# Attention with ten GpSimd additions and six sums a unit in place of eleven and five, and a later choice of experts

### What does this kernel compute?

```python
q = (x @ qw + qb).reshape(B, S, 16, 32).transpose(0, 2, 1, 3)
k = jnp.repeat((x @ kw + kb).reshape(B, S, 4, 32).transpose(0, 2, 1, 3), 4, axis=1)
v = jnp.repeat((x @ vw + vb).reshape(B, S, 4, 32).transpose(0, 2, 1, 3), 4, axis=1)
attn = jax.nn.softmax(jnp.einsum('bhqd,bhkd->bhqk', q, k) / np.sqrt(32), axis=-1)
out = jnp.einsum('bhqk,bhkd->bhqd', attn, v)
src = x + out.transpose(0, 2, 1, 3).reshape(B, S, D) @ ow + ob
src = _rmsnorm(src, norm1_w)
probs = jax.nn.sigmoid(src_flat @ gate_w)
_, sel = jax.lax.top_k(probs, 2)          # the choice of experts
ranks = jnp.take_along_axis(jnp.cumsum(em, axis=0), flat_sel[:, None], axis=1)[:, 0] - 1
padded = zeros.at[scatter_idx].set(x_rep) # rows sent to their experts
```

### Which lines change?

A unit's last group of tiles (13, 14, 15) becomes two: (13, 14), added by GpSimd, and (15,), summed straight from its exponentials. So kt 3 has two D, the sums of the unit before that are still open. The second logits product with the choice of experts (N) moves from g 2, kt 1 to g 2, kt 11, the ranks (K) to g 3, kt 0, and what follows from them to later places. The last unit sums tiles 13, 14 and 15 one by one, as before.

```diff
@@ -711,23 +711,23 @@
 
 
 
-    BASE = ["ABABBAB", "ABVVBABABA", "BAABBABAV", "VDABBABAABAVAA",
+    BASE = ["ABABBAB", "ABVVBABABA", "BAABBABAV", "VDDABBABAABAVAA",
             "BBAABBA", "BVABABAB", "BABABAB", "VVABABBAB",
             "VBABBAB", "AABABVVABABAA", "BBABAVB", "AADABABBABA",
             "BBAABVDVABA", "ADABABABAB", "ABBABMBAVVA", "ABABABBAD"]
-    EXTRA = {0: {11: "O", 13: "O", 15: "O"}, 1: {1: "O", 10: "R", 11: "R", 12: "R", 13: "R"}, 2: {0: "L", 1: "N", 8: "K"}, 3: {}}
+    EXTRA = {0: {11: "O", 13: "O", 15: "O"}, 1: {1: "O", 10: "R", 11: "R", 12: "R", 13: "R"}, 2: {0: "L", 11: "N"}, 3: {0: "K"}}
     ORDER = [[BASE[kt] + EXTRA[g].get(kt, "") for kt in range(KT)] for g in range(KV)]
-    TURN, V_LATE, D_LATE = 13, 4, 1
-
-    GROUPS = [(0, 1, 2, 3), (4, 5, 6, 7), (8,), (9, 10, 11, 12), (13, 14, 15)]
+    TURN, V_LATE, D_LATE = 13, 4, 2
+
+    GROUPS = [(0, 1, 2, 3), (4, 5, 6, 7), (8,), (9, 10, 11, 12), (13, 14), (15,)]
 
     INVERT_AT, ATT_AT, LOW_AT = {4: (0,), 5: (1,), 6: (2,), 7: (3,)}, 8, 9
     SQUARES_AT = {(0, 12): 0, (0, 14): 1, (1, 0): 2, (1, 2): 3}
     POWER_AT, NORM_AT, SCALE_AT = (1, 2), {(1, 1): (0, 1), (1, 3): (2, 3)}, {(1, 8): (0, 1), (1, 9): (2, 3)}
 
-    WEIGH_AT, RANK_AT, FINISH_AT = (2, 2), (2, 5), (2, 8)
-    EXP_AT, INVERT_1_AT, INVERT_2_AT, SUM_AT = 1, 3, 7, 12
-    SENDS = {(3, 1): 0, (3, 3): 1, (3, 5): 2, (3, 7): 3}
+    WEIGH_AT, RANK_AT, FINISH_AT = (2, 9), (3, 0), (3, 2)
+    EXP_AT, INVERT_1_AT, INVERT_2_AT, SUM_AT = (2, 12), (2, 13), (3, 1), (3, 4)
+    SENDS = {(3, 3): 0, (3, 5): 1, (3, 7): 2, (3, 8): 3}
     LATE_SENDS = {(0, 1): 4, (0, 3): 5, (0, 5): 6, (0, 7): 7}
 
     AK, BK, PK = 3, 3, 7
@@ -749,7 +749,9 @@
     EARLY = NA - A_AT[TURN]
     assert A_AT[KT] == NA and all("M" not in o for o in BASE[:TURN])
     NS = len(GROUPS)
-    assert D_LATE == 1 and min(GROUPS[-1]) >= KT - V_LATE
+
+    LATE_TILES = [t for tiles in GROUPS[-D_LATE:] for t in tiles]
+    assert min(LATE_TILES) >= KT - V_LATE
     ADDS = sorted((tiles[k], n, k) for n, tiles in enumerate(GROUPS) for k in range(1, len(tiles)))
     MULTI = [n for n, tiles in enumerate(GROUPS) if len(tiles) > 1]
     GROUP_OF = {t: n for n, tiles in enumerate(GROUPS) for t in tiles}
@@ -1115,7 +1117,7 @@
             def body(c, first=False, last=False):
                 for g in range(KV):
                     for n in range(len(ADDS)):
-                        if last and g == KV - 1 and ADDS[n][1] == NS - 1:
+                        if last and g == KV - 1 and ADDS[n][0] in LATE_TILES:
                             continue
                         add(unit(c, g), n, first and g == 0)
                         if first:
@@ -1224,7 +1226,7 @@
                         if (g, kt) in SCALE_AT and not first:
                             for t in SCALE_AT[g, kt]:
                                 scale(c - 1, t)
-                        if g == 2 and not first and kt == EXP_AT:
+                        if (g, kt) == EXP_AT and not first:
                             sigmoid_exp(c - 1)
 
             body(0, first=True)
@@ -1395,13 +1397,12 @@
                                 attend(u - 1)
                             if kt == LOW_AT:
                                 low(u - 1, (g - 1) % KV)
-                        if g == 2 and not first:
-                            if kt == INVERT_1_AT:
-                                invert_sigmoids(c - 1)
-                            if kt == INVERT_2_AT:
-                                invert_sums(c - 1)
-                            if kt == SUM_AT:
-                                sum_chosen(c - 1)
+                        if (g, kt) == INVERT_1_AT and not first:
+                            invert_sigmoids(c - 1)
+                        if (g, kt) == INVERT_2_AT and not first:
+                            invert_sums(c - 1)
+                        if (g, kt) == SUM_AT and not first:
+                            sum_chosen(c - 1)
 
             for a in range(LED, NA):
                 maximum(0, a, (a - LED, (a - LED) % AK))
@@ -1496,7 +1497,7 @@
                 for j in range(G):
                     last = nc.tensor.matmul(ps_den[HD * j:HD * (j + 1), :], ones[:, 0:HD], PR[:, tile_at(u, kt), j, :], start=False, stop=(kt == KT - 1))
                 if kt == KT - 1:
-                    last.then_inc(den_mm, 1)
+                    last.then_inc(den_mm, D_LATE)
 
             def project_out(c, t, at):
                 bank = take(at)
@@ -1613,7 +1614,7 @@
             body(NC - 1, last=True)
             for kt in range(KT - V_LATE, KT):
                 values(NU - 1, KV - 1, kt)
-                if kt in GROUPS[-1]:
+                if kt in LATE_TILES:
                     tile_denominators(NU - 1, kt)
             for t in range(TT):
                 project_out(NC - 1, t, (TAIL + t, (TAIL + t) % AK))
```

### Where does the old version spend its time?

How to read it: one execution, slowest core, us unless ns; L and a number is a source line. 1 busy time by engine, 2 the same in 40 slices (tenths; PEclk the granted TensorE clock), 3 DMA queues, 4 the chain that set the end, 5 groups by cost and what they waited for, 6 DMA issues and landing times. The chain is left out here.

```text
span 3301.9 us, 45552 instructions
## 1 busy us (share of the span) xinstructions
PE 3118.0 (94%) x16824; PEld 2013.7 (61%) x16824; DVE 2109.9 (64%) x3805; ACT 1608.9 (49%) x3249; POOL 2029.8 (61%) x880
## 2 busy tenths in 40 slices
PE   6998999999999999999999999984999999999992
PEld 4775444544544544545545545433999899889991
DVE  6887888788788778787787787813233333333334
ACT  3441466566656556565565665652333334334332
POOL 3443699899999989989899899992111111111114
PEclk8997799999999999999999999996999999999996
DMA  3665432001011022101101001012333333433237
GB/s 115 213 199 168 121 144 99 11 23 50 20 33 43 17 59 59 47 16 46 33 17 51 23 20 48 14 67 84 71 95 71 81 91 65 99 74 92 50 78 266
DMA packets 135521, 245.50 MB, mean 74 GB/s; under 512 B 30264, under 2 KB 35384, under 8 KB 132774
## 3 DMA queue, kind: packets, MB, share of 16 engines
q1 hardware_dynamic: 117232, 206.56, 19.5%
q0 software_dynamic: 16640, 35.42, 6.1%
q10 hardware_dynamic: 1461, 1.11, 0.1%
HBM read 127.82 MB, written 117.57 MB: 74 GB/s over the span
## 5 line engine op out<-in xcount | busy, mean ns | idle before, releaser
L1253 DVE TENSOR_REDUCE home_mxp<-p_ps_a 128x1 f32<-128x512 f32 x2021 | 1260.4, 680 | 281.8 <-PE p_ps_a L1452 272.7
L1172 ACT ACTIVATE p_PR<-p_ps_b 128x512 f32<-128x512 f32 x2048 | 1063.9, 604 | 704.8 <-PE p_ps_b L1466 692.8
L1033 POOL TENSOR_TENSOR p_PP<-p_PP,p_PR 128x2048 f32<-128x2048 f32 x223 | 1022.6, 4585 | 43.0 <-ACT p_PR L1172 20.0
L1452 PE MATMUL p_ps_a<-home_K,home_Q 96*128 96x512 f32 x2021 | 826.0, 436 | 19.6 <-DVE p_oh L1337 8.2
L1466 PE MATMUL p_ps_b<-home_Q,home_K 98*128 98x512 f32 x2048 | 784.9, 416 | 3.9 <-ACT p_PR L1172 3.7
L1029 POOL TENSOR_TENSOR p_PP<-p_PR 128x2048 f32<-128x2048 f32 x127 | 582.7, 4588 | 113.5 <-ACT p_PR L1172 102.6
L1731 POOL DMA_INDIRECT src_d<-p_YE,p_token x80 | 124.7, 1559 | 832.3 <-DVE p_YE L1857 622.6
L1452 PEld LDWEIGHTS p_ps_a<-home_K,home_Q 96*128 96x128 f32 x2021 | 383.8, 192 | 413.4 <-DVE home_mxp L1253 259.8
L1466 PEld LDWEIGHTS p_ps_b<-home_Q,home_K 98*128 98x128 f32 x2048 | 388.2, 190 | 234.9 <-ACT p_PR L1172 177.9
L1476 PE MATMUL p_ps_pv<-p_PR,p_VS 128*32 128x512 f32 x4096 | 522.4, 611 | 0.0
L1776 ACT ACTIVATE p_hf<-p_ps_h 128x384 f32<-128x384 f32 (+1 forms) x256 | 112.3, 439 | 576.3 <-PE p_ps_h L85 570.3
(11 more groups left out here) (194 smaller groups left out, 3261.7 us busy)
## 6 DMA issues: line engine op xcount, KB each, us to landing
weights_w_raw<-in_L_ffn_w SPq DMA_DIRECT2D x16, 2048.0 KB, 8.5
xe_d<-p_SR SPq DMA_DIRECT2D x20, 1056.0 KB, 10.1
home_Q<-qh_d SPq DMA_DIRECT2D x64, 256.0 KB, 3.8
p_XE<-xe_d SPq DMA_DIRECT2D x16, 792.0 KB, 4.6
src_d<-p_SR SPq DMA_DIRECT2D x9, 1024.0 KB, 6.3
p_XE<-xe_d SPq DMA_DIRECT2D x16, 528.0 KB, 3.7
p_X<-in_x SPq DMA_DIRECT2D x8, 1024.0 KB, 7.8
x_d<-p_x SPq DMA_DIRECT2D x8, 1024.0 KB, 5.3
```

The costliest lines, as they stand in the source:

```text
L1033: nc.gpsimd.tensor_tensor(PP[:, buf, :, :], PP[:, buf, :, :], PR[:, tile_at(u, tile), :, :], ALU.add).then_inc(add_made, 1)
L1172: nc.scalar.activation(PR[:, tile_at(u, kt), j, :], ps_b[:, n % BK, :], ACT.Exp, scale=SCALE).then_inc(ex_made, 1)
L1253: nc.vector.reduce_max(mxp[:, a // (S // CH), a % (S // CH):a % (S // CH) + 1], ps_a[:, bank, :], AXX).then_inc(a_read, 1)
L1452: nc.tensor.matmul(ps_a[:, bank, :], QS[u % QK][0:96, j, t * P:(t + 1) * P], KS[u % KV][0:96, kb * CH:(kb + 1) * CH], start=True, stop=Tru ...
```

### How fast was the old version?

| | |
|---|---|
| time, median of 3 runs (lowest, highest) | 3303.2 us (3293.76, 3303.94) |
| profiled execution, its time and its span | 3303.64 us, 3301.9 us |
| TensorE (PE) busy, whole span | 3118.0 us, 94% |
| VectorE (DVE) busy | 2109.9 us, 64% |
| GpSimd (POOL) busy | 2029.8 us, 61% |
| ScalarE (ACT) busy | 1608.9 us, 49% |
| from 600 to 2100 us, within the attention stage: PE, DVE, ACT, POOL busy | 1491.33, 1203.54, 900.85, 1386.33 us |
| the same stretch: granted TensorE clock | 0.99 |

### What was expected?

TensorE was taken to set the pace in the attention stage. Extra sums +27 us, removed stalls -31 and fewer GpSimd waits -6 gave -10 us, so 3293 us, between 3274 and 3314.

### Did it help?

Slower: a run takes 0.57% more time than it did.

The changed kernel takes 3318.32 us (median of 6 runs, 3312.48 to 3324.99), the kernel before on the same chip 3300.66 us (6 runs, 3293.76 to 3303.94). The ratio is 1.0057, with a 95% interval of 1.0045 to 1.0068: 15 to 22 us slower. The profiled execution has a span of 3318.6 us, against 3301.9.

The account below looks back on a forecast made before the run.

Parts of the forecast that it names:

- 27 us for the extra denominator sums: TensorE, attention stage, kt 3: one more sum in each of 31 units costs 0.86 us, 27 us, at most 33.
- 31 us for the stall at the choice of experts: TensorE behind the one-hot copy: removing seven stalls, 1.17 us idle plus 3.2 us of slow clock each, saves 31 us.
- 6 us for waits for GpSimd: GpSimd in attention: 31 additions removed; waits for them total 13 us, of which half may reach TensorE, saving 6 us.
- The choice of experts at its new place doesn't stall TensorE: At the new place, values and sums of about 3 us follow five products, which should cover the choice.
- The strongest way to the other side: The choice stalls TensorE at its new place too, the clock falls, nothing comes back; extra sums 33 less 6: 3330 us.

### Why was the prediction wrong?

It forecast 3293 us, 10 us faster, and the kernel became 18 us slower, outside the range. It had added up 27 us for the extra denominator sums, less 31 us for the stall at the choice of experts, less 6 us for waits for GpSimd. The main cause of the outcome is the last term: the waits for GpSimd, with the slow clock behind them, did not fall by 6 us but took 20 us more.

**The extra sum costs TensorE 0.86 us a unit, 27 us in 31.** This held. With the sixth sum alone put into the kernel, the stage between its first and last marks became 23.2 us longer in 29 units, with the old stalls as they were; with the 1.4 us of waits for GpSimd that went away, 0.85 us a unit. Nothing absorbs it: VectorE and ScalarE were out of work at its place already (1.94 and 0.97 us in one unit), and wait 0.86 to 0.87 us longer with it.

**The choice of experts at its new place doesn't stall TensorE.** This held too: seven idles of 1.17 us behind the one-hot copy, VectorE's last step of the choice, became none, as values and a sum now run while VectorE chooses.

**That gives back 31 us.** Too much. One chunk's slow stretch, 6.5 us at a granted clock of 0.52, was taken for all seven. Over the whole stage the clock cost 13.6 us before the change, summed over windows of 6 us, not 22: behind the first of the seven idles it did not fall at all, behind four it cost about 1.7 us, and only behind two, that chunk's among them, 3.4 us. With 8.2 us of idle the old stall was worth 21.8 us. The mean granted clock of 0.99 over 1500 us could not have told this, since rounded to two places it allows some 7 to 22 us.

**Waits for GpSimd fall by 6 us.** This is the step that failed. The 6 us were half of 13, scaled up from 6.4 us of ScalarE's waits and 3.9 us of the weight loads', from 600 to 2100 us; TensorE's products themselves had waited only 1.4 us there:

```profile
PE p_ps_den L1490 <- POOL p_PP L1033: 1.4, 5, 0.4
```

ScalarE's waits for GpSimd did go away with the eleventh addition; what they may have given TensorE is within the 0.85 us a sum. But TensorE's own waits for GpSimd rose from 1.4 to 11.0 us, and the clock fell behind three of the six. The later choice brought its ranks and its finish (each row's place with its expert, and its weight) into g 3, the unit in which GpSimd also sends rows to their experts four times, three of them ahead of the addition that TensorE's sum at kt 15 waits for. There TensorE ran dry six times for 1.5 to 2.0 us, with 10.3 us lost to the clock: 21.3 us, nearly all that the choice's old place had given back (23.2 us with the old waits for GpSimd). So the change is left with the price of its sums. Two runs show it. With the sums changed but the choice left at its old place, TensorE waited nowhere for GpSimd from 440 to 2150 us. And in the changed kernel, with nothing moved but the four sends, now behind that addition, idle and slow clock were gone (three sends are some 3.4 us of GpSimd's time, the idle was 1.5 to 2.0 us), and the kernel went from 0.57% above the kernel before to 0.11% below it (interval 0.23% below to 0.01% above), a difference of some 22 us. With the measured terms the sum is 24.6 - 21.8 + 19.9 (21.3 less the old 1.4) = 22.7 us between the marks, where 19.9 were measured; the remaining 2.8 us stay open.

The short waits for GpSimd in the trace before were read as something to be won. In the chunk looked at they stood at this very sum: TensorE's sum at kt 15 of g 3 waited 0.29 us for the addition of tile 12 even then:

```profile
1275.57 1.07 PE L1490 MATMUL p_ps_den<-p_PP,p_ones 128*32 128x512 f32 x8 [0.29 <-POOL p_PP L1033]
```

It was a place with nothing to spare. The ranks and the finish added 4.6 us (3.1 and 1.5) of GpSimd work ahead of it, and only one of the four sends that stood there left, about 1.15 us: 50.0 us of work in place of 46.5. One addition less a unit helps little there, since it is the unit's last and stands behind that sum: the six stalls averaged 1.8 us with ten additions and 2.7 us with eleven. Most of the time that GpSimd was given it spent waiting for exponentials (196.3 us in place of 62.8).

The strongest way to the other side had been named as a stall at the new place of the choice. The stall came, but not at the choice: some 70 us later, through GpSimd. The clock behaves as the trace had shown it: the slow stretches begin behind an idle of TensorE, and the kernel that has no idle of TensorE's own in the stage has a granted clock of 1.00 throughout. The Trainium skill says of this in "TensorE: Matmul & The Clock Gate", Part 1, that "the default state is throttled, and activity releases the throttle". These traces agree as far as they go: the granted clock was 0.50 behind such an idle and 1.00 where TensorE never ran dry.

### What carries over to other kernels?

When work is moved to another place on an engine that takes its instructions in program order, as GpSimd does in these timelines, add up what that engine must do between two deadlines, not over a whole stage: GpSimd waited 196 us for exponentials within 1500 us, and was still late once in each of six chunks. A wait of some tenths of a microsecond that returns at the same instruction is not a small gain, but a sign that this place has no slack. And where a stall is priced with a slow clock behind it, take the clock's cost from short windows over the whole stage, not from one instance.

### What was not expected of the hardware?

An idle of TensorE of 1.5 to 2 us, amid a stage in which it is otherwise busy, can cost more in clock than in itself, and not every time: of six idles at the sum the clock fell behind three (at 805, 1284 and 1765 us), and not behind those at 1046, 1527 and 2005 us, which were as long to within 0.5 us. Behind the one at 1284 us, the clock was 0.50 for 9.6 us, 4.8 us lost behind 1.95 us of idle. The idle's length alone doesn't tell: behind the seven idles of 1.17 us at the old place of the choice the clock fell six times. What decides isn't settled by these runs.
